# Causal mask of transposed attention scores: a TensorE product of identity and triangle into PSUM in place of GpSimd's select on the probabilities

## The edit

Stage C and its semaphore are gone, and GpSimd's list loses its 192 selects. Stage E adds a mask of -1e30 in PSUM, by a product of the identity with a new triangle `maskTb`, ahead of the exponential: one product more in each pass, of 2 x 128 columns or of 4 x 128. Its score products are now accumulated with that of the mask. Stage PV waits for the exponentials themselves. The lists of all five engines are new (cut below; each line holds some 100 stages).

```diff
--- before.py
+++ after.py
@@ -133,7 +133,6 @@
         "y": ("N", (1,), (1,)),
     },
     "POOL": {
-        "c": ("C", range(12), range(12)),
         "m": ("MUL", range(4), ()),
         "d": ("ADD", range(4), ()),
         "r": ("XR", (0,), (0,)),
@@ -152,39 +151,37 @@
 
 ORDER = {
     "PE": """
-        aaapvaaappppwzwzpzpzvzzpzwmzpzmmzmmzmmzmmmtzmmztpmeewepeemempeeoommepemewtoempmmmommeffeepeftewofepp
...
+        apaaavaappzppwzzpzpvzzwzpzzmpwzpzmmmzmzmppmmztwmpmmeemmeempteemoomeemmeemmpeetowpompmffmefemfpeetwee
...
     "POOL": """
-        mdmdmmddmdmdmrdmccdccccmcdccmccdcmdcccmccdncrmcdccmcccdmydnmcccccrdcmcdcccccymdnrmccdccmccdccccccymd
-        mdnrmcccdccmcdccccccymdmdnrmccdccccmdccccccymdnrmdmccdcmccdccccycccnrcccccccccccycnrccccccccccyccccn
-        ccrccccccccyccccccccnccrccyccccccnrccccccyccccccncrcccccyccccncrcccccccccyccccnrccccccyccccccncrcccc
-        cyny
+        mdmdmmddmdmdmdmdmmdrdmdmdmnmdrdmydrnmdymndmrdmdmdymndmdrmdmydmdnmrdmdmydmdmdnmdrmdynyrrnyrnynyrrnynr
+        ynyrrnynyrny
     """,
...
@@ -283,6 +280,7 @@
 
         identb = sb("identb", [128, 128], BF16)
         maskb = sb("maskb", [128, 4, 128], BF16)
+        maskTb = sb("maskTb", [128, 4, 128], BF16)
         triub = sb("triub", [128, 128], BF16)
         onesb = sb("onesb", [128, 128], BF16)
         neghalf = sb("neghalf", [128, 2])
@@ -398,7 +396,6 @@
         nm_high = sem("nm_high")
         nm_part = sem("nm_part")
         max_in = [[sem(f"max_in{h}{p}") for p in range(2)] for h in range(2)]
-        causal = sem("causal")
         pv_done = sem("pv_done")
         f_dve = sem("f_dve")
         var_ready = sem("var_ready")
@@ -537,14 +534,17 @@
 
             def setup():
                 g.memset(neghalf[:, :], -0.5).then_inc(w_pool, 1)
-                g.memset(maskb[:, :, :], 0.0).then_inc(w_pool, 1)
-                pool.wait_ge(w_pool, 2)
+                for tile_ in (maskb, maskTb):
+                    g.memset(tile_[:, :, :], 0.0).then_inc(w_pool, 1)
+                pool.wait_ge(w_pool, 3)
                 g.affine_select(out=maskb[:, :, :], in_=maskb[:, :, :], compare_op=ALU.is_ge, fill=MASKED, base=0,
                                 pattern=[[0, 4], [-1, 128]], channel_multiplier=1).then_inc(w_pool, 1)
+                g.affine_select(out=maskTb[:, :, :], in_=maskTb[:, :, :], compare_op=ALU.is_ge, fill=MASKED, base=0,
+                                pattern=[[0, 4], [1, 128]], channel_multiplier=-1).then_inc(w_pool, 1)
                 pool.wait_ge(w_dve, BALL_DVE)
                 for p in range(2):
                     g.memset(vaug[:, p, :, :, :], 0.0).then_inc(w_pool, 1)
-                pool.wait_ge(w_pool, 5)
+                pool.wait_ge(w_pool, 7)
                 for p in range(2):
                     g.memset(vaug[:, p, :, :, HD:HD + 1], 1.0).then_inc(w_pool, 1)
 
@@ -566,13 +566,6 @@
                 dst = (rq, rk)[kind][:, pair * 2 * T:(pair + 1) * 2 * T]
                 g.tensor_tensor(dst, t1[:, a % 2, :], t2[:, a % 2, :], ALU.add).then_inc(rope_sum, 1)
 
-            def clear(it, k):
-                gone(pool, "E", it, k)
-                heads = 2 if k % 3 < 2 else 4
-                v = prob[:, (12 * it.n + k) % NP, :].rearrange("p (h t) -> p h t", h=heads)[:, :, 0:TILE]
-                g.affine_select(out=v, in_=v, compare_op=ALU.is_ge, fill=0.0, base=0,
-                                pattern=[[0, heads], [1, TILE]], channel_multiplier=-1).then_inc(causal, 1)
-
             def power(it, which):
                 pool.wait_ge(var_ready, 2 * it.n + which + 1)
                 g.tensor_tensor(rstd[:, :], ve[:, :], neghalf[:, :], ALU.pow).then_inc(rstd_done, 1)
@@ -587,9 +580,7 @@
 
             setup()
             for stage, it, k in plan("POOL"):
-                if stage == "C":
-                    clear(it, k)
-                elif stage == "MUL":
+                if stage == "MUL":
                     rope_product(it, k)
                 elif stage == "ADD":
                     rope_total(it, k)
@@ -670,7 +661,7 @@
                 if it.before(2).real:
                     act.wait_ge(pv_done, 4 * it.before(2).n + 4)
                 else:
-                    act.wait_ge(w_pool, 7)
+                    act.wait_ge(w_pool, 9)
                 b = bank("V", it, 0)
                 a_.activation(vaug[:, it.par, :, :, 0:HD],
                               ps[:, b, 0:T].rearrange("p (n h d) -> p n h d", n=NT, h=NH), ACT.Copy).then_inc(taken[b], 1)
@@ -859,7 +850,7 @@
                 if k in (0, 6):
                     pe.wait_ge(stacked[k // 6][it.par], stacked_count(it))
                 if it.n == 0 and k == 0:
-                    pe.wait_ge(w_pool, 3)
+                    pe.wait_ge(w_pool, 5)
                 free("M", it, k)
                 dst = ps[:, S1[k % 2], :]
                 if r == 0:
@@ -899,19 +890,23 @@
                 if r < 2:
                     for j in range(2):
                         h = 4 * u + 2 * r + j
-                        last = mm(ps[:, b, j * T:(j + 1) * T], head(KS, it, h, rows, slice(0, TILE)),
-                                  head(QS, it, h, rows, slice(0, T)), start=True, stop=True)
+                        mm(ps[:, b, j * T:(j + 1) * T], head(KS, it, h, rows, slice(0, TILE)),
+                           head(QS, it, h, rows, slice(0, T)), start=(j == 0), stop=False)
+                    last = mm(ps[:, b, :].rearrange("p (h t) -> p h t", h=2)[:, :, 0:TILE], identb[:, :], maskTb[:, 0:2, :],
+                              start=False, stop=True)
                 else:
                     for j in range(4):
                         h = 4 * u + j
-                        last = mm(ps[:, b, j * TILE:(j + 1) * TILE], head(KS, it, h, rows, slice(TILE, T)),
-                                  head(QS, it, h, rows, slice(TILE, T)), start=True, stop=True)
+                        mm(ps[:, b, j * TILE:(j + 1) * TILE], head(KS, it, h, rows, slice(TILE, T)),
+                           head(QS, it, h, rows, slice(TILE, T)), start=(j == 0), stop=False)
+                    last = mm(ps[:, b, :], identb[:, :], maskTb[:, :, :].rearrange("p h t -> p (h t)"), start=False, stop=True)
                 last.then_inc(full[b], 1)
 
             def times_values(it, u):
 
                 first = 12 * it.n + 3 * u
-                pe.wait_ge(causal, first + 3)
+                gone(pe, "E", it, 3 * u + 1)
+                gone(pe, "E", it, 3 * u + 2)
                 if u == 0:
                     gone(pe, "V", it, 0)
                 if u % 2 == 0:
```

More of the change, by code:

```diff
@@ L160 @@
-        mopeemgmeopeegemmotgmmogtfvmeempefemepefoefememeoeemmgomgpmmotgmmgtfvmmpfmeefpeemfmeemopeemoeegmegem
-        motgmmogtfvmmpeefmepefemfmpeemoeeoegegemmomgmtommgtfvmmpfmeefpemfmeeoeemmegeoeemgemmotgmmogeetfveefm
-        emefomfmommeegegeemmgemmotgmmoeeffeetveefofoeeeegeegooggffffgggg
+        apaaavaappzppwzzpzpvzzwzpzzmpwzpzmmmzmzmppmmztwmpmmeemmeempteemoomeemmeemmpeetowpompmffmefemfpeetwee
+        gmoogeemeemgeeogmmggogmgpmgvfmfmmftfmwpeemgeegtweegmoogempmgeeggeegegoomfpfmmmfvftpmmmmeegmegpeewtog
@@ new lines @@
+        epgogggeewpgeegeevmmooffpmmfmmmmtfvmmmemgeegeptwoeegpgeegggoeepggeewoopmffpmmmmffmpwtgmgpmemmmeemgeo
+        geeggotpggvgeeweemepmepmoommffpmfwtfpmmmgeegmeempemeggootggwpggmegeeeeopemmpompmffmfmvfmtpmgmmgepeem
+        gepgoeggtevmoggpgmmeeeemmeeommommffmtfmmpmvfemeeeteepgopgemeogepgemeegggmomggofmmmmtfpvmfpmmfmeeteee
+        egomgommepmmegeemmmgpteemoommffeeefvemeetofmpomemmgmgememmeepgtepmgmeooeffevfmmetfmeemmmoogpeempgmeg
+        meoeetmgmmpoeeffevfmmeftpeemmoommgeepgmmeegtemgeemommomeveeffeeftmfmoomeemmgegmemmgotmmeemmgoeeffvte
@@ L163 @@
+        emfemmoeefeeomemgegtemmgmmoomgfmeefeeteeoofefeeeeogeggogffffgggg
     """,
     "DVE": """
[L165 to L168, removed]
@@ L169 @@
-        hpmmsmmtmmhtgfmyfpmmspmfmsngmmhmmmtmmhtgfmypfmmpmfssngmmhmmmtmmmhtgfmyfpmmspfmmnsgmmhmmmtmmhgtffymmm
-        fmngmmhmmmmtgmmyhftffnggffyfnggy
+        aaaaaapppzzwzpkzzpzzwkzpmzpzwkzmmpzmzmmkmmhtzpwmmmpmmhtmmmpmmkmmhtpwmkffmpmmhftnmwgcmmipmmiikiimmimh
+        yffmmtpfwnmmphgtcimwkimmiiiiyfmmfmmhptfmmmnmpgmhcptiwikpiiwiimkmyffmmmmmhmtfmmnpmmghtcpiwiipkiiipywf
+        fkmmmmmpmfhntpgwmmmmcimmkhptiiipiiwmmkmypmmffmhptfwmnpmmgmcmmikhitpiiimkiwpmmypmmffmsmshfmtnmpgmcpim
+        mihstsimiiimmmmypmhmmmfftmmmmfshptnsgcpimmspiimimiimmhmmmtffymmhmftnspsgmmmmmmphmmmtgmmhffmmytmfmnmm
@@ L171 @@
+        spmmgmhptmgmmsyhffmmtfmmsmnpgmmmmphtmgsmmsffmhymtfpmmngmpmmhtmsmmmmhgyffmtfmsnmmgmmhmmmtmmmhgmyfftmm
+        mfngmmhtmmmmmgmhytfffnggffyfnggy
     """,
     "ACT": """
-        apaapppvpwkwpkpvpwpkpeeweepeekpeoeepeewepkoeeepfeewepkpgeoegepeegepkovwfpeeeegewegpkpgoeeeeeeopfvkpg
-        eegweepeegwpeekeoeeepopfvpegeekgweepegwkoeeeeeeppopfpkegeveegweepgwoeekeveeeoppfpwgpgeekepgeevpekwpe
-        eoeeeesposppfvgspgseepeegeepospeeeseeeofggeeegeeeeeeeoeeofeevpeepeespeegseoeegegovpeepeesepfeeeeeoee
@@ L176 @@
```

(17 more changed lines are left out.)

## The computation

```python
# first layer, x: (8, 256, 128)
q_lat, k_lat = rope(q @ q2l_w.T + q2l_b), rope(k @ kv2l_w.T + kv2l_b)
att = jnp.einsum('bhql,bhkl->bhqk', q_lat @ wqk_w.T + wqk_b, k_lat) * L ** (-0.5)
att = jnp.where(causal[None, None], att, -jnp.inf)
att = jax.nn.softmax(att, axis=-1)
y = jnp.einsum('bhqk,bhkl->bhql', att, v_lat) @ l2o_w.T + l2o_b
x = _layernorm(x + (y @ cproj_w.T + cproj_b))
x = _layernorm(x + mixture_of_8_experts(x))
# second layer
scores = jnp.einsum('bhqd,bhkd->bhqk', q, k) / math.sqrt(hd)
scores = jnp.where(causal[None, None], scores, jnp.asarray(-10000.0, scores.dtype))
ctx = jnp.einsum('bhqk,bhkd->bhqd', jax.nn.softmax(scores, axis=-1), v)
x = _layernorm(x + (ctx @ Wo + bo))
x = _layernorm(x + ternary_mlp(x))
```

## The kernel as it stood

| | before |
|---|---|
| three runs, median (lowest to highest) | 506.97 us (502.7 to 506.99) |
| the profiled execution, its own time | 502.99 us |
| its span | 501.3 us |
| TensorE matmuls, busy | 420.1 us (84%), 3317 instructions |
| TensorE weight loads, busy | 274.5 us (55%) |
| VectorE, busy | 366.2 us (73%) |
| ScalarE, busy | 259.1 us (52%) |
| GpSimd, busy | 211.1 us (42%), 315 instructions |
| granted TensorE clock, mean | 0.913 |

### Profiler output for the unedited kernel

How to read it: one execution, slowest core, us unless ns; L and a number is a source line. 1 busy time by engine, 2 the same in 40 slices (tenths; PEclk the granted TensorE clock), 3 DMA queues, 4 the chain that set the end, 5 groups by cost and what they waited for, 6 DMA issues and landing times.

```text
span 501.3 us, 9940 instructions
## 1 busy us (share of the span) xinstructions
PE 420.1 (84%) x3317; PEld 274.5 (55%) x3353; DVE 366.2 (73%) x1036; ACT 259.1 (52%) x533; POOL 211.1 (42%) x315
## 2 busy tenths in 40 slices
PE   3777799787988889797698898999999999999754
PEld 3445556555655656565465554655665656556433
DVE  3366858868998998969889597686778678675241
ACT  4644098825656575574553442346637464555510
POOL 2444167824556483664632222333425242353410
PEclk9857789979999999989889796799999999999876
DMA  5555131611314124041243222121223212210000
GB/s 158 102 89 81 47 80 49 112 32 47 92 27 111 43 66 104 18 100 53 48 91 61 60 59 65 26 62 44 64 53 82 68 34 64 52 46 19 5 10 10
DMA packets 50423, 30.51 MB, mean 61 GB/s; under 512 B 6507, under 2 KB 50038, under 8 KB 50358
## 3 DMA queue, kind: packets, MB, share of 16 engines
q1 hardware_dynamic: 50086, 29.88, 26.4%
q10 hardware_dynamic: 288, 0.01, 0.0%
HBM read 6.40 MB, written 2.10 MB: 17 GB/s over the span
## 4 chain that ended last, share of the span: by engine, by line
PE 33%; issue 7%; DVE 5%; POOL 2%; ACT 2%; SPq 1%; DMA 1%; POOLq 0%; DVEq 0%; ACTq 0%; another core or an unknown queue 0%
PE ps L922 4%; PE ps L902 3%; PE ps L992 3%; PE ps L873 3%; PE ps L996 3%; PE ps L985 3%; PE ps L875 2%; PE ps L907 2%; SPq L496 1%; PE ps L867 1%; PE ps L828 1%; PE ps L925 1%; DVE x L1227 1%; PE ps L943 1%; POOL rstd L578 1%
## 5 line engine op out<-in xcount | busy, mean ns | idle before, releaser
L573 POOL TENSOR_SCALAR_AFFINE_SELECT prob<-prob 128x256 f32<-128x256 f32 (+1 forms) x192 | 94.0, 499 | 105.2 <-ACT prob L682 102.4
L682 ACT ACTIVATE prob<-ps 128x512 f32<-128x512 f32 x192 | 107.2, 596 | 37.2 <-PE ps L902 23.5
L1194 DVE TENSOR_REDUCE nm<-ps 128x2 f32<-128x512 f32 x128 | 84.8, 683 | 17.6 <-PE ps L875 17.1
L637 ACT ACTIVATE tb<-ps,lb 64x256 f32<-64x256 f32 x128 | 60.0, 469 | 48.2 <-PE ps L823 46.5
L555 POOL TENSOR_TENSOR t<-tb,cst 128x512 f32<-128x512 f32 x32 | 41.1, 1286 | 53.2 <-ACT tb L637 53.2
L578 POOL TENSOR_TENSOR rstd<-ve,neghalf 128x2 f32<-128x2 f32 x32 | 22.6, 706 | 95.8 <-DVE ve L1216 95.3
L873 PE MATMUL ps<-KS,QS 96*128 96x256 bf16 (+1 forms) x256 | 50.2, 278 | 8.5 <-DVE nm L1194 2.5
L902 PE MATMUL ps<-QS,KS 112*128 112x256 bf16 (+1 forms) x256 | 47.0, 287 | 3.6 <-DMA QS<-mT 1.3
L1190 DVE TENSOR_REDUCE nm<-ps 128x4 f32<-128x512 f32 x64 | 43.7, 683 | 6.2 <-PE ps L869 3.6
L922 PE MATMUL ps<-prob,vaug 128*32 128x256 f32 x512 | 42.3, 401 | 1.5 <-issue 0.8
L1295 DVE SCALAR_TENSOR_TENSOR acc<-ps,gate,acc 128x128 f32<-128x128 f32 x128 | 35.8, 344 | 7.8 <-PE ps L985 7.4
(11 more groups left out here) (198 smaller groups left out, 765.3 us busy)
## 6 DMA issues: line engine op xcount, KB each, us to landing
KS<-parts SPq DMA_DIRECT2D x48, 128.0 KB
QS<-parts SPq DMA_DIRECT2D x48, 128.0 KB
QS<-parts SPq DMA_DIRECT2D x96, 32.0 KB
KS<-parts SPq DMA_DIRECT2D x96, 32.0 KB
QS<-mT SPq DMA_DIRECT2D x32, 64.0 KB, 2.5
xin<-x SPq DMA_DIRECT2D x8, 128.0 KB, 3.0
xf<-x SPq DMA_DIRECT2D x8, 128.0 KB, 2.3
x_scratch<-xo SPq DMA_DIRECT2D x8, 128.0 KB, 1.8
```

The lines of the kernel that those rows point to most:

```text
L573: g.affine_select(out=v, in_=v, compare_op=ALU.is_ge, fill=0.0, base=0, pattern=[[0, heads], [1, TILE]], channel_multiplier=-1).then_inc(c ...
L637: ins = a_.activation(tb[dst, a % 2, g * T:(g + 1) * T], ps[src, b, g * T:(g + 1) * T], ACT.Identity, bias=lb[src, col:col + 1])
L682: a_.activation(prob[:, (12 * it.n + k) % NP, :], ps[:, S2[k % 2], :], ACT.Exp).then_inc(taken[S2[k % 2]], 1)
L1194: v.tensor_reduce(nm[:, it.par, 1, h:h + 2], ps[:, b, :].rearrange("p (h t) -> p h t", h=2), AX.X, ALU.max, negate=True).then_inc(taken[b], 1)
```

## Timing with the edit

New time over old: 1.0201, so slower.

The kernel after takes 515.89 us (median of 4 runs, 513.29 to 522.95) against 504.91 us before on the same chip (4 runs, 502.7 to 506.99): a ratio of 1.0201, interval 1.0113 to 1.0289. Some executions, here the one of 522.95 us, are longer at a lower clock: medians count them, ratios leave them out. The profiled execution took 513.29 us, with a span of 511.5 us against 501.3.

A forecast was written before the change was run, and what follows sets the result against it. TensorE was taken to bound the second layer and share the first's limit with VectorE. Terms of +12, +7, -7, -2 and -3 us gave net +7 on 507, so 514 us, range 499 to 526.

The forecast's parts named there:

- Products in the second layer: Second layer: the added mask products land nearly wholly on TensorE, 15 us less what fills existing gaps, +12 us.
- the price per product: On TensorE: next matmul starts 0.12 us after a 256-column mask, 0.23 after a 512-column one; 1.9 us an item.
- Products in the first layer: First layer: gaps on TensorE take half of the 15 us of added mask products, leaving +7 us.
- The freed GpSimd queue: First layer: without selects, rotary products no longer wait in GpSimd's queue behind a select awaiting its exponential, -7 us.
- The drain at the end: End of the kernel: the drain loses a few select latencies, -2 us.
- The regenerated lists: All engines' instruction order: the regenerated order may recover some waits, -3 us.
- The other way that the forecast named: First layer packs 1.5 us an item tighter, -12 us; second loses only 5; ends at 500. Over 1% faster: 0.24.

## Looking back

### Why the prediction was right on the total and wrong in its terms

The forecast was 514 us, slower by 7, and the kernel took 515.9, slower by 11 (interval of the ratio 1.0113 to 1.0289). The direction held, and so did its main reason: TensorE is the limit of the second layer and GpSimd is not, and 192 mask products put on TensorE outweigh 94 us of selects taken off GpSimd. But two terms were mis-sized by more than 10 us each, in opposite directions, and the total came out close because they cancelled: that was luck. Below, "old order" and "new order" are the orders in which the engines go through their stages, in the kernel before (without its selects) and in the kernel after. An item is one sequence in one layer.

**Main cause.** The time went into the mask products on TensorE. In the old order the kernel with the products took 534.15 us, and the kernel with neither select nor product 502.74 us. TensorE's busy time, weighted by the granted clock in stretches of 2 us, is 427.9 us with them and 390.5 us without: 37.4 us of work at full clock, where the forecast had 30.

**Products in the second layer, forecast +12 us: wrong, +24.** In the old order an item of the second layer took 23.4 us with the products and 20.4 without, 3.0 us where the forecast had 1.9. Gaps took almost none of it: over six items TensorE's idle time fell from 3.8 to 1.7 us. The step that failed is the price per product: 0.12 and 0.23 us, read from two places where the mask that the kernel already had was followed by full-height matmuls. The new masks stand among scores of 64 rows. There a mask was followed after 0.21 us (256 columns) or 0.33 us (512). It also parted score passes that had run side by side, in different halves of the rows: in one such place, scores for the exponential and for the maximum were both through in 0.34 us without it and stood one after the other with it. When the products of the second layer used 64 rows, with the number of products and columns unchanged, the kernel fell from 534.15 to 518.66 us and the item from 23.4 to 21.8 us. How the price splits between the changes of height and the lost overlap was not measured. The Trainium skill, "TensorEngine Tiling (Array Packing)", Key Properties, says that different tiles can compute in parallel and that changing the tiling mode drains TensorE; the spacing of 0.32 us around each 128-row product, against 0.23 us when all was of 64 rows, agrees, and so do score matmuls of the two halves that started 0.02 us apart.

**Products in the first layer, forecast +7 us: about right.** There scores have 112 rows and masks 128, and what follows a mask started 0.11 us after it (256 columns) or 0.22 us (512), close to the forecast's 0.12 and 0.23. The last product of the first layer's routing came at 314.2 us with the products and 307.4 without, both in the old order. But about half of these 6.8 us is clock: up to these products, the time lost at the lower clock (one less the granted clock, summed over stretches of 2 us) is 33.7 us with the mask products and 30.1 without. So that this term fits is in part chance.

**The freed GpSimd queue, forecast -7 us in the first layer: wrong, nothing seen.** In the old order the same product of the first layer's routing came at 307.4 us without selects and mask products, against 306.4 with the selects. The rotary products were not held up by selects ahead of them in a way that mattered. In the second layer the item went from 20.9 to 20.4 us, and the whole kernel to 0.9886 of its time (0.9727 to 1.0044), a gain that the interval does not make certain.

**The drain at the end, forecast -2 us: wrong, nothing.** From the last product of the last item to the end of the span it took 501.3 - 492.25 = 9.05 us before and 511.5 - 502.46 = 9.04 us after. From the last product of the seventh item to that of the eighth it took 16.7 and 17.0 us.

**The regenerated lists, forecast -3 us: wrong, -18.** With the products, the old order gave 534.15 us and the new one 515.89. It did not recover waits, as the forecast had it: TensorE was idle for 63.6 us in the old order and 62.2 us in the new. The same matmuls took 468.0 and 449.3 us of busy time, at mean granted clocks of 0.908 and 0.947; weighted by the clock they are 427.9 and 429.7 us. The lead arose in the first 342 us. In the second layer an item took 24.0 against 23.4 us, but the new order had put off more work into that stretch, 1,217 matmuls against 1,181, and the time per matmul was 0.12 us in both. In the old order, for example, TensorE worked 1.76 of the 5 us from 45 us on, and the 10 us behind them, almost fully busy, ran at 1.2 GHz. The Trainium skill, "TensorE: Matmul & The Clock Gate", section "What's actually happening", says that the clock follows how busy TensorE has recently been; the fall behind this idle stretch agrees. That the clock is the whole of the 18 us follows from the records of two traces; no run changed the clock alone, so it is not shown by experiment, and what in the new order keeps the clock up is open.

Put together, by the medians: -2 us for the selects, +31 for the products, -18 for the new order, which is +11 on 505.

**The other way that the forecast named.** It held that the new order might pack the first layer 12 us tighter while the second lost only 5. A part of this came about, with the clock as the larger cause: the last product of the first second-layer item started 8.2 us earlier than before, up to it the kernel before had lost 34 us at the lower clock and the kernel after 17, and over the next six items the kernel after was 18 us slower.

**What stays open.** In the new order the products seemed to cost less than in the old: taking them all out gave back 10 us, and cutting them to 64 rows in the second layer gave 517.38 us, no gain. In both the granted clock was lower than in the kernel after (0.914 to 0.934 and 0.915 to 0.933, against 0.947 to 0.953), which takes back part of what less work gives. For the cut to 64 rows the traces show it: the work at full clock fell by 11.5 us (429.7 to 418.2), as in the old order (11.1), but the busy time fell by only 2.1 us and the idle time rose by 4.5. A part of that clock loss came between 200 and 250 us, before any product that the cut had changed. Why the clock was lower in these kernels is not known, and neither is the wait behind the idle time: over six items of the second layer TensorE was idle for 6.3 us with the 64-row products in the new order, 2.4 us in the old.

### What to carry to other kernels

Price an added matmul from a row with the neighbours that it will have: among 64-row matmuls a 128-row product cost its streaming, a wider spacing on both sides, and passes that no longer ran side by side, 3.0 us an item here instead of 1.9. Moving work from an engine with slack to the one that sets the pace buys only the latency that something really waited for; here taking away 94 us of selects gave about 2 us, with an interval that allows up to 14. And before a new order of stages is credited with better packing, compare idle time and granted clock: here the idle time was nearly the same, 63.6 and 62.2 us.

### What the runs showed that was not expected

- A second, identical mask product started 0.12 us (256 columns) or 0.22 us (512) after the first, with no change of height between; doubling all products in the new order cost 18 us, introducing them in the old order 31 us.
- In the new order less work on TensorE went with a lower clock: without the products it was 0.914 to 0.934, and only 10 us came back; with each product twice it was 0.936 to 0.954. In the old order it was not so: the profiled executions had 0.913 without the products and 0.908 with them.
- Score matmuls of 64 and 48 rows in opposite halves of the rows started 0.02 us apart and ran together.
